# Taking high and low x of product P3 in one 512-column matmul, with x operations of VectorE placed elsewhere

### What does this kernel compute?

```python
x = x + jnp.einsum('bsi,boi->bso', x, weight[adapter_ids])
Bx = jnp.einsum('bni,bri->bnr', x, B[adapter_ids])
x = x + jnp.einsum('bnr,bor->bno', Bx, A[adapter_ids])
```

### Which lines change?

P3 joins the paired kinds from batch 1 on. Its seed now also fills the right half of the bank with zeros. Its eviction becomes a ScalarE copy of the right half and a VectorE add of the left half. A "zero" tile of one column is new. The forms of group two are drawn at earlier steps of group one. From batch 1 on, of the next batch's first pieces, two sums and one low part move from group two to steps 26, 28 and 30 of group one, the others move by one or two steps, and the loads move along. Left out of the diff below are the load steps and their waits, the numbering of the x operations, and the tile's memset. The last low part of the second pieces (lo4) moves from step 50 to 53.

```diff
@@ -93,7 +93,7 @@
 
 def paired(g):
 
-    return UNIT[g][0] > 0 and UNIT[g][2] in ("P1", "P6", "P5", "P4", "P7")
+    return UNIT[g][0] > 0 and UNIT[g][2] != "P2"
 
 
 def bank_numbers():
@@ -143,7 +143,7 @@
         SEED_NO[g] = len(SEED_NO) + 1
     if kind == "P1":
         P1_NO[g] = len(P1_NO) + 1
-    if paired(g) and (kind in HOME_OF or kind == "P7"):
+    if paired(g) and kind != "P6":
         RIGHT_NO[g] = len(RIGHT_NO) + 1
     if paired(g) and kind == "P6":
         NU_NO[g] = len(NU_NO) + 1
...
@@ -370,6 +371,11 @@
         def y_of(b, j):
             return kept_y(j) if isinstance(b, int) and b == LAST else in_four(y[j % 2])
 
+        def c_seeded(g):
+
+            b, j, kind = UNIT[g]
+            return y_of(b, j)[:, 0 if kind == "P2" else 2, :]
+
         def last_parts(lo, j):
 
             first = (lo * 2 + j % 2) * PIECE
...
@@ -594,7 +604,9 @@
             def copy_right(g):
 
                 act.wait_ge(unit_done, g + 3)
-                if kind_of(g) == "P7":
+                if kind_of(g) in SEEDED:
+                    copy(seeded_home(g), right_bank(g)).then_inc(right_copied, 1)
+                elif kind_of(g) == "P7":
                     if UNIT[g][1] > 0:
                         act.wait_ge(evicted, EVICTED[place(UNIT[g][0], UNIT[g][1] - 1, "P7")])
                     copy(nu[:, :], right_bank(g)).then_inc(right_copied, 1)
@@ -616,12 +628,15 @@
                 else:
                     act.wait_ge(evicted, EVICTED[place(b, j, "P1" if kind == "P2" else "P5")])
                 bank_released(g)
-                copy(bank(g), (q11 if kind == "P2" else q12)[:, at(j)]).then_inc(seeded, 1)
-
-            def evict_seeded(g):
+                kept_sum = (q11 if kind == "P2" else q12)[:, at(j)]
+                if paired(g):
+                    act.wait_ge(zero_ready, 1)
+                    copy(right_bank(g), zero[:, :].to_broadcast([P, HALF_TOK]))
+                copy(bank(g), kept_sum).then_inc(seeded, 1)
+
+            def seeded_home(g):
 
                 b, j, kind = UNIT[g]
-                act.wait_ge(unit_done, g + 3)
                 if kind == "P2" and b < LAST and j >= 2:
                     act.wait_ge(y_lo_ready, b * OT + j - 1)
                     act.wait_ge(stored[j % 2], 16 * (b * 4 + j // 2))
@@ -629,8 +644,13 @@
                     act.wait_ge(added[j % 2], 16 * (b * 4))
                 elif kind == "P3" and b == LAST:
                     act.wait_ge(evicted, EVICTED[place(b, j, "P7")])
-                n = 0 if kind == "P2" else 2
-                copy(y_of(b, j)[:, n, :], bank(g)).then_inc(seed_evicted, 1)
+                return c_seeded(g)
+
+            def evict_seeded(g):
+                act.wait_ge(unit_done, g + 3)
+                if UNIT[g][0] > 0:
+                    act.wait_ge(seed_evicted, SEED_NO[g] - 1)
+                copy(seeded_home(g), bank(g)).then_inc(seed_evicted, 1)
 
             def split_form(f, piece, raw):
                 copy(form_part(f, piece, 0), in_k(raw)).then_inc(x_hi_ready, 1)
@@ -685,7 +705,7 @@
                         copy_right(g - 1)
                     if g in NU_STEP:
                         copy_nu(NU_STEP[g])
-                    if kind_of(g - 1) in SEEDED:
+                    if kind_of(g - 1) in SEEDED and not paired(g - 1):
                         evict_seeded(g - 1)
                     if kind_of(g + 1) in SEEDED:
                         seed(g + 1)
@@ -712,39 +732,39 @@
                         for i in range(2):
                             act.wait_ge(x_op_done, X_FIRST["s2", i])
                             split_form(5, i, (x_raw[A11], x_raw[A12])[i])
-                    if prev and u in (0, 15):
-                        piece = int(u == 15)
+                    if prev and u in (0, 10):
+                        piece = int(u == 10)
                         act.wait_ge(x_loaded[A12], 16 * (b * 2 + piece + 1))
                         form_free(place(b - 1, OT - 1, "P2"))
                         split_form(1, piece, x_raw[A12])
-                    if u in ((13, 21) if first else (4, 19)):
-                        piece = int(u >= 19)
+                    if u in ((13, 21) if first else (3, 14)):
+                        piece = int(u in (14, 21))
                         act.wait_ge(x_op_done, x_op(b, "s3", piece))
                         if prev:
                             form_free(place(b - 1, OT - 1, "P7"))
                         split_form(6, piece, x_raw[A21])
-                    if u in ((16, 27) if first else (12, 27)):
-                        piece = int(u >= 27)
+                    if u in ((16, 27) if first else (8, 19)):
+                        piece = int(u in (19, 27))
                         act.wait_ge(x_op_done, x_op(b, "s4", piece))
                         if prev:
                             form_free(place(b - 1, OT - 1, "P3"))
                         split_form(2, piece, x_raw[A22])
-                    if more and u in ((32, 42) if first else (30, 42)):
+                    if more and u in ((32, 42) if first else (27, 42)):
                         piece = int(u == 42)
                         act.wait_ge(x_loaded[A11], 16 * (b * 4 + 3 + piece))
                         form_free(place(b, OT - 1, "P1"))
                         split_form(0, piece, x_raw[A11])
-                    if more and u in (34, 45):
+                    if more and u in ((34, 45) if first else (32, 45)):
                         piece = int(u == 45)
                         act.wait_ge(x_op_done, x_op(b, "s1", piece))
                         form_free(place(b, OT - 1, "P5"))
                         split_form(4, piece, x_raw[A21])
-                    if more and u in (36, 48):
+                    if more and u in ((36, 48) if first else (34, 48)):
                         piece = int(u == 48)
                         act.wait_ge(x_loaded[A22], 16 * (b * 4 + 3 + piece))
                         form_free(place(b, OT - 1, "P4"))
                         split_form(3, piece, x_raw[A22])
-                    if more and u in (37, 49):
+                    if more and u in ((37, 49) if first else (35, 49)):
                         piece = int(u == 49)
                         act.wait_ge(x_op_done, x_op(b, "s2", piece))
                         form_free(place(b, OT - 1, "P6"))
...
@@ -911,6 +932,10 @@
                     y_home(b, b > 0, j)
                     sub(c_tile(b, j, 3), product_, q12[:, at(j)]).then_inc(evicted, 1)
                     sub(c_tile(b, j, 1), q21[:, at(j)], product_).then_inc(evicted, 1)
+                elif kind in SEEDED:
+                    dve.wait_ge(right_copied, RIGHT_NO[g])
+                    dve.wait_ge(seed_evicted, SEED_NO[g] - 1)
+                    add(c_seeded(g), bank(g), c_seeded(g)).then_inc(seed_evicted, 1)
                 elif b > 0:
                     dve.wait_ge(right_copied, RIGHT_NO[g])
                     add(home(g), bank(g), home(g)).then_inc(evicted, 1)
@@ -1033,49 +1058,55 @@
                         split_t(b - 1)
                     if prev and u in A_LO:
                         split_a(b - 1, A_LO[u])
-                    if u in ((13, 20) if first else (1, 17)):
-                        piece = int(u in (17, 20))
+                    if u in ((13, 20) if first else (1, 12)):
+                        piece = int(u in (12, 20))
                         for quad in (A11, A21):
                             dve.wait_ge(x_loaded[quad], 16 * (b * 4 + 1 + piece))
                         add(x_raw[A21][:, :], x_raw[A21][:, :], x_raw[A11][:, :]).then_inc(x_op_done, 1)
                         if prev:
                             dve.wait_ge(x_hi_ready, x_hi_op(b, "hi2", piece))
                             split_form(1, piece, x_raw[A12])
-                    if u in ((14, 22) if first else (5, 21)):
-                        piece = int(u in (21, 22))
+                    if u in ((14, 22) if first else (4, 15)):
+                        piece = int(u in (15, 22))
                         dve.wait_ge(x_hi_ready, x_hi_op(b, "hi7", piece))
                         split_form(6, piece, x_raw[A21])
                         dve.wait_ge(x_loaded[A22], 16 * (b * 4 + 1 + piece))
                         if first:
                             dve.wait_ge(x_loaded[A12], 16 * (piece + 1))
                         add(x_raw[A22][:, :], x_raw[A22][:, :], x_raw[A12][:, :]).then_inc(x_op_done, 1)
-                    if u in ((15, 25) if first else (9, 25)):
-                        piece = int(u == 25)
+                    if u in ((15, 25) if first else (6, 17)):
+                        piece = int(u in (17, 25))
                         dve.wait_ge(x_op_done, x_op(b, "a22_a12", piece))
                         sub(x_raw[A22][:, :], x_raw[A22][:, :], x_raw[A21][:, :]).then_inc(x_op_done, 1)
-                    if u in ((18, 29) if first else (13, 29)):
-                        piece = int(u == 29)
```

(60 more changed lines are left out.)

### What does the profiler show before the change?

One profiled execution on the slowest core, in us unless ns is written; L12 is line 12 of the kernel. 1 busy time (PEld: TensorE's weight loads), 2 busy tenths in 40 slices (PEclk: granted clock), 3 DMA queues, 4 the chain that ended last, 5 costly groups with the idle time before them and its releaser, 6 DMA issues.

```text
span 1394.9 us, 25814 instructions
## 1 busy us (share of the span) xinstructions
PE 1370.7 (98%) x8963; PEld 1255.4 (90%) x8963; DVE 1287.3 (92%) x1642; ACT 933.9 (67%) x1415; POOL 89.5 (6%) x106
## 2 busy tenths in 40 slices
PE   8899999999999999999999999999999999999997
PEld 7899998899888998889988899889998899988897
DVE  7999999989998999989999899998999989999885
ACT  6345667677667777767667776677776676776663
POOL 0000001100011000110001100110001100011000
PEclk9999999999999999999999999999999999999998
DMA  7777879997799987999769998799878998789843
GB/s 271 273 243 235 283 233 271 294 284 282 251 264 301 288 281 225 297 275 304 271 212 310 285 300 269 210 317 278 294 253 240 298 290 279 255 252 289 251 146 121
DMA packets 111810, 368.70 MB, mean 264 GB/s; under 512 B 12096, under 2 KB 25408, under 8 KB 111680
## 3 DMA queue, kind: packets, MB, share of 16 engines
q1 hardware_dynamic: 97280, 314.61, 63.9%
q0 software_dynamic: 14112, 51.39, 20.4%
q10 hardware_dynamic: 288, 1.05, 0.2%
HBM read 304.09 MB, written 62.91 MB: 263 GB/s over the span
## 4 chain that ended last, share of the span: by engine, by line
PE 92%; DVE 3%; issue 2%; DMA 1%; SPq 1%; ACT 0%; POOL 0%; POOLq 0%; DVEq 0%; ACTq 0%
PE tb L1186 37%; PE tb L1199 29%; PE tb L1194 20%; PE bx L1129 4%; PE ta L1142 2%; DVE w_raw L860 1%; DMA kept<-xT 1%; DVE w_lo L863 1%; DVE form L863 1%; DVE kept L860 0%; PE bx_second L1212 0%; ACT w_hi L554 0%; SPq L521 0%; DVE kept L863 0%; PE ta L1227 0%
## 5 line engine op out<-in xcount | busy, mean ns | idle before, releaser
L554 ACT ACTIVATE w_hi<-w_raw 128x1024 fp32r<-128x1024 f32 x448 | 475.1, 1061 | 365.8 <-PE tb L1186 222.3
L863 DVE TENSOR_TENSOR w_lo<-w_raw,w_hi 128x1024 fp32r<-128x1024 f32 x448 | 547.4, 1223 | 76.8 <-ACT w_hi L554 74.7
L1186 PE MATMUL tb<-form,w_hi 128*128 128x512 f32 x2240 | 560.2, 392 | 0.0
L1199 PE MATMUL tb<-form,w_lo 128*128 128x256 f32 x3584 | 502.7, 283 | 7.5 <-DVE w_lo L863 7.3
L1199 PEld LDWEIGHTS tb<-form,w_lo 128*128 128x128 f32 x3584 | 479.4, 191 | 31.3 <-DVE w_lo L863 9.6
L1186 PEld LDWEIGHTS tb<-form,w_hi 128*128 128x128 f32 x2240 | 407.5, 189 | 78.8 <-DVE nu L860 1.1
L1194 PE MATMUL tb<-form,w_hi 128*128 128x256 f32 x2685 | 350.8, 283 | 4.7 <-ACT w_hi L554 4.0
L1194 PEld LDWEIGHTS tb<-form,w_hi 128*128 128x128 f32 x2685 | 336.7, 192 | 10.5 <-issue 3.5
L860 DVE TENSOR_TENSOR w_raw<-w_raw 128x1024 f32<-128x1024 f32 x214 | 261.3, 1221 | 0.2 <-DMA w_raw<-wT 0.2
L863 DVE TENSOR_TENSOR form<-kept,form 128x1024 fp32r<-128x1024 f32 (+2 forms) x82 | 91.3, 1117 | 3.4 <-ACT form L554 3.2
L842 POOL DMA_DIRECT2D w_raw<-wT x42 | 38.5, 917 | 839.7 <-DVE w_lo L863 837.1
(11 more groups left out here) (56 smaller groups left out, 662.3 us busy)
## 6 DMA issues: line engine op xcount, KB each, us to landing
w_raw<-wT SPq DMA_DIRECT2D x406, 512.0 KB, 5.6
kept<-xT SPq DMA_DIRECT2D x66, 512.0 KB, 6.0
outT<-y SPq DMA_DIRECT2D x56, 512.0 KB, 6.1
outT<-y POOLq DMA_DIRECT2D x56, 512.0 KB, 8.1
x_first<-xT SPq DMA_DIRECT2D x46, 512.0 KB, 6.1
w_raw<-wT POOLq DMA_DIRECT2D x42, 512.0 KB, 8.6
a_raw<-aT SPq DMA_DIRECT2D x56, 128.0 KB, 6.6
outT<-kept SPq DMA_DIRECT2D x16, 256.0 KB, 2.8
```

The lines of the kernel that those rows point to most:

```text
L554: return nc.scalar.activation(out, in_, COPY)
L863: return nc.vector.tensor_tensor(out, a, b, SUB)
L1186: last = nc.tensor.matmul(pair_bank(g), weights, form[f][:, k * TOKENS:(k + 1) * TOKENS], start=begins, stop=False, skip_group_check=True)
L1199: last = nc.tensor.matmul(bank(g), w_lo[g % 2][:, k * P:(k + 1) * P], form[f][:, at(2 * k)], start=False, stop=k == KT - 1, skip_group_che ...
```

### How long did it take before?

| what | value |
|---|---|
| median of 3 runs | 1396.36 us (1394.89 to 1396.46) |
| the profiled execution's own time | 1396.48 us |
| its span | 1394.9 us |
| TensorE matmul busy | 1370.7 us, 98% |
| TensorE weight load busy | 1255.4 us, 90% |
| VectorE busy | 1287.3 us, 92% |
| ScalarE busy | 933.9 us, 67% |
| TensorE in the chain that ended last | 92% |
| mean granted TensorE clock | 0.996 |

### What happened to the run time?

Slower: a run takes 2.5% more time than it did.

The changed kernel takes 1430.3 us (median of 6 runs, 1429.4 to 1432.7) against 1396.1 us: 34.2 us more, a ratio of 1.025 with a 95% interval of 1.0237 to 1.0263. The prediction was 1397.6 us and no difference.

A forecast was written before the change was run, and what follows sets the result against it. TensorE was taken to bound the kernel in the stretch the change touches: 1396.4 - 4.8 (P3 gain) + 6.0 (waits at six boundaries) = 1397.6 us, range 1390.8 to 1403.5. Chances: faster by over 0.2% 0.35, within 0.2% 0.35, slower 0.30.

The forecast's parts named there:

- the paired P3 gains 0.085 us a unit: P3 units, seven batches of eight: one 512-column matmul replaces two 256-column ones, 56 x 0.085 = 4.8 us gained on the path.
- The price of the pairing: Each paired P3 costs VectorE an add out of PSUM, 0.33 us to the next operation; ScalarE has room for the zero fill.
- The lateness: Late group two: four P3 adds make VectorE 1.3 us late; TensorE waits 1.0 to 1.2 us at six batch boundaries, 6.0 us.
- The room: Next batch's start: the low-weight product's operand is ready about 0.3 us before it can begin, which absorbs part of the lateness.
- the crowded x operations are swallowed by idle time: Group one: x operations are crowded forward, but idle time there should swallow most of it; nothing was added to the sum.
- The strongest way to the other side: Group one: up to four x operations ahead make TensorE wait another 1 us in seven batches, 1404.6 us; slower given 0.30.

### Why was the prediction wrong?

The main cause of the measured +34.2 us is that the forms of group two are drawn into steps 1 to 20 of group one, where VectorE and ScalarE serve TensorE in strict order. With the new steps alone and P3 unchanged the kernel took 1424.1 us against 1396.3. With P3 paired alone, at the old steps, it took 1401.5. With P3 paired and only those forms drawn forward it took 1431.7 us, and moving two of VectorE's operations in that kernel by one step each, with all work kept, brought it to 1412.6 us.

- *TensorE bounds the stretch, and the paired P3 gains 0.085 us a unit, 4.8 us in all.* The gain is right: a P3 unit went from 2.86 to 2.77 us. But TensorE did not stay the bound everywhere: its share of the chain that ended last fell from 92% to 68%.
- *The price of the pairing is VectorE's add, not ScalarE's zero fill.* Right: P3 paired at the old steps took 1401.5 us, and 1394.0 with only that add left out.
- *The lateness arrives at step 3 of the next batch, a wait of 1.0 to 1.2 us, 6 us in all.* Right in place, a little small: that step became 1.37 us longer in the changed kernel. The place owes something to luck. With P3 paired and lo4 at its old step the same lateness stood mostly at step 52 (0.93 us), for a bank that VectorE had not read, and only 0.23 us at step 3. The prediction's own terms (1.3 us of lateness, TensorE 0.3 us sooner, 0.3 us of room) also make 1.3 us and not 1.0 to 1.2. The room was too small: in that row the operand was there 0.56 us before the matmul, and where TensorE does wait 0.05 us of this remain, so 0.5 us could be used, which gives 1.1.
- *In group one the crowded x operations are swallowed by idle time.* This is the step that failed. Steps 7, 16, 17 and 18 became 0.92, 0.25, 2.11 and 0.72 us longer in each of batches 2 to 6, about 4.0 us a batch where none was put into the sum. About 3.3 us of this came in every batch from 1 on, and the rest from two drops of TensorE's clock that followed such a wait.
- *The strongest way to the other side: the crowding in group one makes TensorE wait 1 us in each of seven batches, 1404.6 us.* The right mechanism, with about a quarter of its size, and it was given a place only beside the sum.

Two errors lie under the failed step. First, idle time was added up as if it were a store. Before the change VectorE had idled 1.62 us at step 15 (0.9 in two of the batches), waiting for ScalarE's high weights. An operation that stands behind such a wait in the program cannot use it. In the changed kernel that wait even grew, to 2.44 us, because ScalarE's step 14 got a split of 1.07 us ahead of the weights: in the kernel with P3 paired and only the forms of group two drawn forward, moving this split one step earlier gave back 14.4 us (1431.7 to 1417.3), about half of it in waits and half in clock drops that no longer followed them. ScalarE, busy 67% of the span, had been taken as having room. It has on average, not in that step. The Trainium skill, in "PSUM — Partial Sum Buffer", section "Engine vs sequencer instructions", states that the queues of ScalarE and VectorE are strict FIFO; by that page, too, the trace's 2.44 us are lost to the operations behind them.

Second, the room, the time by which an operand is ready before the matmul that takes it, was read at one place, step 3. The low weights of step 7 had 0.3 to 0.5 us before the change, those of step 6 2.6 to 2.7. Two x operations of 1.13 us each, moved from step 5 to step 4, stand ahead of step 6's weights: of 2.7 us of room 0.05 was left, and the split of t (of the low-rank product), behind them, came late for the ta matmuls ahead of step 7. Timeline of the changed kernel, batch 3:

```profile
563.95 1.40 DVE L884 TENSOR_TENSOR t_parts<-bx,t_parts 32x512 fp32r<-32x512 f32 x2
...
565.40 0.73 PE L1173 MATMUL ta<-t_parts,a_parts 128*128 128x512 f32 x2 [0.54 <-DVE t_parts L884]
```

There are seven such waits, 3.8 us in all. This account of step 7 is read from the traces, no run tested it. At step 17 the room had been 2.5 us. The count of x operations ahead of its weights had grown by four, 4.5 us.

The two profiled executions part the difference, 33.2 us, as follows. Steps 7 and 16 to 19 are 26.6 us of it, with about 3.1 us in two clock drops. Steps 3, 4 and 52 are 7.6 us, the lateness from the add. All else is 1.0 us less than before: the 4.8 us gained by P3, less small waits that came new. Step 7 became 0.75 us longer with the new steps alone and 0.92 with P3 paired too, since with the pairing VectorE comes 0.2 us later to these steps (of the room at step 6, 0.25 us was left without it and 0.05 with it). Not settled is how much the clock cost in each of the other executions; one with 1432.7 us had a granted clock of 0.991, the profiled one with 1429.4 us 0.994.

### What carries over to other kernels?

When small work is moved between steps of engines that run in program order, compute for each step how long before its use the next operand is ready, on each engine that feeds the bound one, and count what now stands ahead of it; busy share and summed idle time don't answer this. Idle time that is a wait for another engine is no room for what stands behind it, and a helper engine at 67% can still have one step that is too full. A wait that vanishes at one place after a move must be looked for one stage later before the move is called a gain.

### What did the runs show of the hardware?

TensorE's granted clock fell to half after some of the longer waits, and so made the waits dearer. Changed kernel, stretches of 12 us (the single figure behind GpSimd's busy time is the clock, as a share of full speed):

```profile
420.00:432.00 12.00, 10.05 (x48) 8.33 (x47) 11.12 (x15) 6.17 (x11) 1.79 (x2) 0.86 0.84 237
432.00:444.00 12.00, 12.00 (x72) 10.58 (x71) 11.39 (x16) 7.75 (x12) 1.78 (x2) 1.00 1.03 279
```

And the timeline of the kernel with the new steps alone, right behind such a wait:

```profile
423.29 1.21 PE L1230 MATMUL tb<-form,w_lo 128*128 128x256 f32 x8 [1.94 <-DVE w_lo L884]
424.34 0.79 PE L1173 MATMUL ta<-t_parts,a_parts 128*128 128x512 f32 x2
424.93 3.45 PE L1217 MATMUL tb<-form,w_hi 128*128 128x512 f32 x8
428.22 1.11 PE L1230 MATMUL tb<-form,w_lo 128*128 128x256 f32 x8
429.16 2.00 PE L1217 MATMUL tb<-form,w_hi 128*128 128x512 f32 x8
```

Eight matmuls took 3.45 us instead of 2.00, so these alone lost 1.45 us, and with the ta matmuls ahead of them such a step was 1.6 us longer than one without a drop. Between batches 1 and 7 the changed kernel had two such drops, the one with the new steps alone five, and so had the one with only the forms of group two drawn forward. In all three the wait at step 17 was 1.93 to 1.96 us in every batch. The kernel with ScalarE's split moved, with 1.2 us there (1.68 in one batch), had none. (Every kernel here, the one before too, also has a drop at the very end, and most have one in batch 0.) A wait of that length doesn't always bring a drop: the same 1.94 us in batch 3 of the changed kernel brought none. The start-to-start time here, 3.29 us over eight, is 0.41 us, of the lower level, 1.2 GHz. The Trainium skill, in "TensorE: Matmul & The Clock Gate", section "Wait — 56ns, not 53.3ns?", states 426.7 ns for 512 columns at that level, and the trace agrees nearly.
